# Order of the first loads and division of 50 counts between two engines in the node stage

**Trace summary.** One profiled execution on the slowest core, in us unless ns is written; L12 is line 12 of the kernel. 1 busy time (PEld: TensorE's weight loads), 2 busy tenths in 40 slices (PEclk: granted clock), 3 DMA queues, 4 the chain that ended last, 5 costly groups with the idle time before them and its releaser, 6 DMA issues. The chain is left out here.

```text
span 3121.1 us, 70786 instructions
## 1 busy us (share of the span) xinstructions
PE 2767.0 (89%) x16494; PEld 2111.0 (68%) x16601; DVE 2257.2 (72%) x7307; ACT 1874.1 (60%) x4558; POOL 1929.2 (62%) x1955
## 2 busy tenths in 40 slices
PE   0997899999999999879999999999997954999998
PEld 0886556655556555668888888888886954666675
DVE  3898777777777677579999999999997664223223
ACT  6785555555555555468888888887886342222322
POOL 5563777777777777667777777777775225332232
PEclk9998999999999999989999999999999555999999
DMA  7643333333333333356666666666667252122320
GB/s 195 238 163 107 129 125 129 127 128 121 127 126 128 128 124 127 115 188 210 209 211 209 210 212 206 214 207 206 215 208 136 83 160 96 63 69 63 114 65 10
DMA packets 238192, 460.32 MB, mean 147 GB/s; under 512 B 52982, under 2 KB 152842, under 8 KB 237880
## 3 DMA queue, kind: packets, MB, share of 16 engines
q0 software_dynamic: 88144, 239.64, 23.2%
q1 hardware_dynamic: 148390, 219.08, 22.2%
q10 hardware_dynamic: 1600, 0.92, 0.2%
HBM read 290.77 MB, written 175.44 MB: 149 GB/s over the span
## 5 line engine op out<-in xcount | busy, mean ns | idle before, releaser
L1054 POOL DMA_INDIRECT s_y<-ysctab,s_w x830 | 799.5, 963 | 265.9 <-issue 255.1
L1186 PE MATMUL s_pO<-s_eq,s_msg 128*128 128x128 f32 x6640 | 914.4, 281 | 36.1 <-DVE s_msg L1153 27.2
L1186 PEld LDWEIGHTS s_pO<-s_eq,s_msg 128*128 128x128 f32 x6640 | 845.6, 192 | 138.9 <-issue 120.9
L786 POOL DMA_INDIRECT rec<-e_rec,e_place x784 | 758.6, 968 | 265.5 <-issue 201.3
L1102 ACT COPY sums<-s_pO x831 | 483.2, 582 | 208.8 <-PE s_pO L1186 207.4
L1181 PE MATMUL s_pO<-s_zero_b 128*128 128x512 bf16 x725 | 277.1, 382 | 30.1 <-issue 22.4
L951 PE MATMUL e_pW<-e_fc,e_h 64*128 64x256 f32 x1568 | 298.2, 460 | 2.9 <-DVE e_rec L880 2.4
L879 DVE TENSOR_SCALAR e_rec<-e_pW,e_shb 128x128 f32<-128x128 f32 x392 | 136.3, 348 | 225.0 <-PE e_pW L951 224.0
L1082 ACT ACTIVATE s_eq<-iota,s_w 128x128 f32<-128x128 f32 x830 | 287.5, 397 | 11.3 <-DMA s_w<-rec 11.3
L1143 DVE TENSOR_TENSOR s_ev<-s_y,s_w 128x384 f32<-128x384 f32 x415 | 227.2, 548 | 41.7 <-DMA s_y<-ysctab,s_w 39.9
L800 ACT ACTIVATE e_h<-e_pH 128x512 f32<-128x512 f32 x196 | 117.1, 597 | 197.2 <-PE e_pH L936 137.4
(11 more groups left out here) (301 smaller groups left out, 4929.6 us busy)
## 6 DMA issues: line engine op xcount, KB each, us to landing
s_w<-rec SPq DMA_DIRECT2D x208, 528.0 KB
s_y<-ysctab,s_w POOLq DMA_INDIRECT x830
ysctab<-n_ysc SPq DMA_DIRECT2D x49, 256.0 KB, 2.1
rec<-e_rec,e_place POOLq DMA_INDIRECT x784
buf<-e_zeros SPq DMA_DIRECT2D x48, 172.0 KB, 2.8
x_w<-in_L_ffn_w SPq DMA_DIRECT2D x16, 512.0 KB, 5.4
x_w<-in_L_ffn_w SPq DMA_DIRECT2D x8, 1024.0 KB, 7.6
x_xb<-buf SPq DMA_DIRECT2D x8, 952.0 KB
```

The lines of the kernel that those rows point to most:

```text
L786: pool.indirect_dma_start(k.rec, bass.IndirectOffsetOnAxis(ap=place[:, j, g:g + 1], axis=0), rec[:, j, g, :], None).then_inc(sent[j].sem, 16)
L1054: pool.indirect_dma_start(y[:, s_, :], None, k.ytab, bass.IndirectOffsetOnAxis(ap=w[:, c_, q, D + 1:D + 2].bitcast(I32), axis=0)).then_inc ...
L1186: add = nc.tensor.matmul(pO[:, bass.ds(at[q] + a * P, P)], msg[:, m % 4, g % 2, 2 * a:2 * a + 2, :].rearrange("p b u -> p (b u)"), eq[:, m ...
```

**Timings so far.**

- time, median of 3 runs (us): 3124.79 (3121.55 to 3124.94)
- profiled execution: its time, its span (us): 3122.87, 3121.1
- busy: PE, DVE, ACT, POOL (share of the span): 89%, 72%, 60%, 62%
- DMA over the span: 460.32 MB, mean 147 GB/s

**Task.**

```python
def _layernorm(x, axis=-1, eps=1e-05):
    m = jnp.mean(x, axis=axis, keepdims=True)
    v = jnp.var(x, axis=axis, keepdims=True)
    return (x - m) / jnp.sqrt(v + eps)

edge_index = jnp.stack([src, dst])
xn = _layernorm(x, axis=-1)
x = x + _L0_gnn_ref(xn, edge_attr_8, edge_attr_4, ..., edge_index) + _L0_mix_ref(xn[None], ...)[0]
x = x + _L0_ffn_ref(_layernorm(x, axis=-1)[None], ...)[0]
```

**Change tried.** VectorE no longer waits for the edge inputs before it takes the statistics; that wait stands behind the stage's loop. It makes 14 of the 50 counts ahead of the statistics (a comparison, then a reduction, in two buffers), and ScalarE the other 36. GpSimd sets the small tiles to their constants first, and issues the loads of `dst`, `edge_attr_4` and `edge_attr_8` once the fifth of seven parts of x has landed.

```diff
--- before.py
+++ after.py
@@ -279,6 +279,9 @@
 
 
         XT = 7
+        SHARE = 14
+        at_least = sb("at_least", [P, 2, GP], BF16)
+        compared, added, shared = sem("compared"), sem("added"), sem("shared")
         x_in = [sem(f"x_in{i}") for i in range(NT // XT)]
         w_in, w1_in, ahead_in = sem("w_in"), sem("w1_in"), sem("ahead_in")
         src_padded, padded, src_in, rest_in = sem("src_padded"), sem("padded"), sem("src_in"), sem("rest_in")
@@ -400,15 +403,7 @@
                 nc.gpsimd.iota(iota_i[:, :], pattern=[[1, P]], base=0, channel_multiplier=0)
                 nc.gpsimd.memset(dst_i[:, ELAST:GP], 0).then_inc(padded, 1)
                 pool.wait_ge(padded, 2)
-                for to, of in edge_parts("dst", dst_i, 1):
-                    pool.dma_start(to, of).then_inc(rest_in, 16)
                 nc.gpsimd.memset(ones[:, :], 1.0)
-                nc.gpsimd.memset(k.sh[:, ELAST * 4:GP * 4], 0.0)
-                nc.gpsimd.memset(k.attr[:, ELAST * 8:GP * 8], 0.0).then_inc(padded, 1)
-                pool.wait_ge(padded, 3)
-                for name, to, w in (("edge_attr_4", k.sh, 4), ("edge_attr_8", k.attr, 8)):
-                    for to_, of in edge_parts(name, to, w):
-                        pool.dma_start(to_, of).then_inc(rest_in, 16)
                 nc.gpsimd.memset(acc[:, NT - 1, :], 0.0).then_inc(x_zeroed, 1)
                 nc.gpsimd.memset(wg[:, :, :, :], 0.0).then_inc(memsets, 1)
                 nc.gpsimd.memset(vf[:, :, :, P:P + 1], 1.0)
@@ -416,10 +411,16 @@
                 nc.gpsimd.memset(k.fc2[:, :], 0.0)
                 nc.gpsimd.memset(before[:, :], 1.0)
                 nc.gpsimd.memset(zer[:, :], 0.0).then_inc(memsets, 1)
-
+                nc.gpsimd.memset(k.sh[:, ELAST * 4:GP * 4], 0.0)
+                nc.gpsimd.memset(k.attr[:, ELAST * 8:GP * 8], 0.0).then_inc(padded, 1)
                 pool.wait_ge(memsets, 2)
                 nc.gpsimd.affine_select(out=before[:, :], in_=before[:, :], compare_op=ALU.is_ge, fill=0.0,
                                         base=-1, pattern=[[1, P]], channel_multiplier=-1).then_inc(memsets, 1)
+                pool.wait_ge(padded, 3)
+                pool.wait_ge(x_in[NT // XT - 3], 16)
+                for name, to, w in (("dst", dst_i, 1), ("edge_attr_4", k.sh, 4), ("edge_attr_8", k.attr, 8)):
+                    for to_, of in edge_parts(name, to, w):
+                        pool.dma_start(to_, of).then_inc(rest_in, 16)
                 ahead_loads = load_edge_weights(k, pool, ahead_in)
                 for b in range(NT):
                     if b == 0:
@@ -446,12 +447,28 @@
                 dve.wait_ge(padded, 2)
                 nc.vector.tensor_copy(tile_f[:, :], tile_i[:, :])
                 nc.vector.tensor_copy(k.iota[:, :], iota_i[:, :])
-                dve.wait_ge(rest_in, 16 * 9)
                 nc.vector.memset(mask[:, :], 0.0).then_inc(masked, 1)
                 dve.wait_ge(masked, 1)
                 for h in range(4):
                     m = nc.vector.memset(mask[32 * h:32 * h + 32, 32 * h:32 * h + 32], 1.0)
                 m.then_inc(masked, 1)
+
+                def compare(i):
+                    if i >= 2:
+                        dve.wait_ge(added, i - 1)
+                    nc.vector.tensor_scalar(at_least[:, i % 2, :], bins[:, :], NT + 1 - SHARE + i - 0.5, 2.0, ALU.is_ge, ALU.mult).then_inc(compared, 1)
+
+                dve.wait_ge(bins_ready, 1)
+                compare(0)
+                for i in range(SHARE):
+                    if i + 1 < SHARE:
+                        compare(i + 1)
+                    dve.wait_ge(compared, i + 1)
+                    b = NT + 1 - SHARE + i
+                    nc.vector.tensor_reduce(out=least[:, b:b + 1], in_=at_least[:, i % 2, :], op=ALU.add, axis=AX).then_inc(added, 1)
+                dve.wait_ge(added, SHARE)
+                own = least[:, NT + 1 - SHARE:NT + 1]
+                nc.vector.tensor_scalar(own, own, -float(GP), None, ALU.add).then_inc(shared, 1)
 
                 for n in range(NT):
                     if n % XT == 0:
@@ -501,7 +518,8 @@
                         done[0] += 1
                         m.then_inc(placing, 1)
                         dve.wait_ge(placing, done[0])
-                    dve.wait_ge(leasts, NT + 1)
+                    dve.wait_ge(leasts, NT + 1 - SHARE)
+                    dve.wait_ge(shared, 1)
                     link(nc.vector.tensor_tensor(count[:, :], least[:, 0:NT], least[:, 1:NT + 1], ALU.subtract))
                     nc.vector.tensor_scalar(count[:, :], count[:, :], 0.5, None, ALU.mult).then_inc(count_ready, 1)
                     dve.wait_ge(totalled, 1)
@@ -545,6 +563,7 @@
                 dve.wait_ge(keyed, 4)
                 nc.vector.tensor_tensor(k.rows[:, :], bin_i[:, :], src_i[:, :], ALU.bitwise_or)
 
+                dve.wait_ge(rest_in, 16 * 9)
                 wait(dve, kv_added, NT - 1)
                 dve.wait_ge(masked, 2)
                 for ch in range(2):
@@ -567,7 +586,7 @@
                             act.dma_start(wg[h * MUL:(h + 1) * MUL, chunk, m, :], w).then_inc(w1_in, 16)
                 act.wait_ge(halved, 1)
                 act.wait_ge(bins_ready, 1)
-                for b in range(NT + 1):
+                for b in range(NT + 1 - SHARE):
                     if b >= 4:
                         act.wait_ge(leasts, b - 3)
                     nc.scalar.activation(signs[:, b % 4, :], bins[:, :], ACT.Sign, bias=halves[:, b:b + 1], accum_out=least[:, b:b + 1])                        .then_inc(leasts, 1)
```

**After the run.** The edit hardly moved the run time (-0.32%).

The changed kernel takes 3113.0 us (median of 8 runs, 3109.27 to 3119.22) against 3124.04 us of the kernel before (8 runs, 3119.7 to 3127.07, taken with it): a ratio of 0.9968, 95% interval 0.9958 to 0.9977. That is about 11 us less. The profiled execution took 3112.8 us with a span of 3111.0.

The account below looks back on a forecast made before the run. The bound was the first normalization, behind ScalarE's counts and VectorE's statistics of x: statistics end near 56 us, plus 4.7, so it begins near 60.5 instead of 72.86, 12.3 us less: 3112.5 us, range 3105 to 3119.

Parts of the forecast that it names:

- That two chains end together, within three to four microseconds: Before the first normalization: ScalarE ends last, VectorE and x only three to four microseconds ahead, so both have to move.
- ScalarE's chain: at the latest 23.0 us plus 36 counts: ScalarE before the square root: even starting no earlier than 23.0 us, 36 counts of 0.93 us end at about 56.6.
- VectorE's counts: 1.6 us each, to about 39: VectorE before the statistics: free at about 15 us, 14 counts at 1.6 us, 22.5 us in all, end at about 39.
- That x has landed by the time the counts are done: Loads of x: not sharing queues with attributes, x is in by about 39 us; 49 statistics of 0.34 us end near 56.
- From the last statistics to the normalization: 4.7 us: Last stretch before the first normalization: 4.7 us from statistics ending near 56 us, so normalization begins near 60.5.
- Its three terms, 1.4, 1.5 and 1.6: Parts of that last stretch: 1.4 us of short operations, 1.5 of table load and root, 1.6 of the reciprocal's chain.
- That the stage behind it only shifts: Stage after the first normalization: works tile by tile and should only shift, since the moved loads are needed late.
- The way to the other side: late loads collide with the first tiles, GpSimd's marks come late: First tiles: late attributes and weights land during stores, GpSimd's first comparisons are late; 13 us or more given back, 3126 us.

**Why the prediction was right, and the step of it that missed.**

The forecast was 3112.5 us, with a range of 3105 to 3119; measured were 3113.0 us, against 3124.04 before. The forecast gain was 12.3 us and 11.0 came. That the times still agree to half a microsecond is partly luck: the forecast started from 3124.79 us, and the kernel before measured 0.75 us less in the 8 runs.

**The main cause.** The program gains about 11 us because the first normalization, on which all later work of the stage hangs, begins 10.74 us earlier (62.12 us instead of 72.86). Two chains lead up to it, and both had to be moved. With the counts all put back on ScalarE alone it begins at 66.82 us (3116.11 us, beside 3122.01 of the kernel before in that series), because ScalarE is again the later one. With the loads alone put back in their old order it begins at 69.30 us (3119.4 us in the same series, not to be told from before), because the statistics wait for x until 63.64 us.

**That two chains end together, within three to four microseconds.** Right. In the kernel before VectorE waited 4.08 us for ScalarE's root, and in the run with the old order of the loads, where ScalarE's chain alone was short, the start gained 3.56 us. With all counts on ScalarE it gained 6.04, and the whole change gives 10.74.

**ScalarE's chain: at the latest 23.0 us plus 36 counts.** The length was right (36 counts took 33.7 us), and the start was set safely too late. It began at 17.0, since GpSimd zeroes a tile of weights earlier and ScalarE could issue its loads sooner. It ended at 50.5 us and set nothing.

**VectorE's counts: 1.6 us each, to about 39.** Slightly too long: 1.48 us each, from 16.3 to 37.1.

**That x has landed by the time the counts are done.** This is the step that missed. The prediction took x to be free of the attributes by about 39 us; but they are issued when five of seven parts have landed, and the last 106 KB of x, 106 rows on two DMA engines, trickled in beside them, so that VectorE had the end of x only at 56.45 us. It waited 5.53 us for it. With the edge inputs, and the weights behind them, held back until all of x was in, x landed by 31.6 us, the wait was gone, the normalization began at 56.74, and the kernel took 3108.17 us, beside 3122.01 of the kernel before.

**From the last statistics to the normalization: 4.7 us.** Too long: 3.3 (58.84 to 62.12). Its three terms, 1.4, 1.5 and 1.6, add up to 4.5 and not to 4.7, and ScalarE, done at 50.5, had loaded the table of the square root (1.28 us) during VectorE's work, so only 0.24 us of root were left in the chain. Those 1.4 us and the nearly 2 us from the counts paid back part of the 5.53, which is why the start, forecast at 60.5 us, came at 62.12, only 1.6 us later. Two terms that were too long hid most of the wait that was left out.

**That the stage behind it only shifts.** Right. From the first normalization to the stage's last product on TensorE the kernel before takes 208.88 us and the changed one 208.99.

**The way to the other side: late loads collide with the first tiles, GpSimd's marks come late.** It did not happen. GpSimd's first two marks were done at 53.5 us, and VectorE needed them only at 70.2. In the kernel that holds the loads back until all of x is in they ended at 61.0, and the same stretch took 209.90 us, so about 0.9 us is what this way cost there. The marks then lay beside VectorE's short operations, two of which took 0.82 and 0.50 us instead of 0.21 and 0.19; the difference adds up to about that much.

**What to carry to other kernels.**

When two engines reach a meeting point within a few microseconds of each other, work out the end of both chains after the change; shortening one gains at most the distance to the other, and the two halves together gain more than each alone. Where a load has to be first, hold the others back until its very last piece is in, not nearly: the smallest piece of it can end last, above all if it lies on few DMA engines. Look at the packets and the bytes of each queue in a short window, not only at the bandwidth.

**What the runs showed of the hardware.**

Two queues at work together took turns packet for packet (100 and 101 packets in 4 us), and so shared the bytes 1.02 to 0.10 MB.

A load of 106 rows of 1 KB ran on two of the 16 DMA engines: with no other load beside it, 82 packets in 1.7 us at 13.8% of the 16 engines. Beside loads with rows of up to 25 KB its end and what was left of x, 106 packets, took 28 us; with those loads held back it took 2.6 us.

VectorE's comparison of 128 x 784 took 1.42 us while GpSimd was setting a tile, and 0.57 without; its reduction next to it took 0.95 and 0.96. The Trainium skill, "GPSIMD Engine Reference", section "Key points", says that GpSimd shares its SBUF interfaces with VectorE and that some forms of VectorE's instructions contend with it. The comparison agrees with that, and so does the shift of `src` at 11.1 us in the changed kernel, which took 2.14 us beside a memset of GpSimd, where the mask of the same size after it took 0.64.
